# A Mamba block with experts: dt taken from x_proj's rows, a second SBUF tile for dA, and the statistics of x on ScalarE

### What is the reference?

```python
xn = _layernorm(x, axis=-1)                      # eps 1e-5
# Mamba: 512 inner channels, 16 states
xs, z = split(xn @ in_proj_w.T)
xs = silu(causal_conv4(xs) + conv_b)
dt_r, Bm, Cm = split(xs @ x_proj_w.T, [16, 16, 16])
dt = softplus(dt_r @ dt_proj_w.T + dt_proj_b)
h_t = exp(dt_t * A) * h_{t-1} + dt_t * Bm_t * xs_t   # 16 states a channel, in order of time
y = (sum_n h * Cm + D * xs) * silu(z)
h = _ln(y @ out_proj_w.T + xn, ln1_w, ln1_b)     # eps 1e-12
h = _ln(leaky(h @ ffn_w1 + ffn_b1) @ ffn_w2 + ffn_b2 + h, ln2_w, ln2_b)
# experts: softmax over the best 2 of 8
logits = xn/|xn| @ c_norm.T + xn @ w_route.T
e = sum_e gate_e * (gelu(xn @ w1_e + b1_e) @ w2_e + b2_e)
out = x + h + e
```

### Which lines change?

`dtrT`, the copy of x_proj's first 16 rows with a row of ones, is gone: `brows` has 128 rows, zero but for x_proj's 48 and a row of ones at row 64, and the weights of dt are padded to match, so that dt's product runs over 128 rows. The gates' product with the experts' bias is padded in the same way. The `stir` products between the first chunk's dt products are gone. A second slot in each chunk takes dA from SBUF. From the third chunk on, the mean of x is summed by a Copy on ScalarE and its variance by a Square, and GpSimd works out the scale from the sums; the first two chunks keep VectorE's statistics. Many slot numbers move by one to four.

```diff
-        wdt_s = sb("wdt_s", [DTR + 1, DI])
+        wdt_s = sb("wdt_s", [P, DI])
-        brows = sb("brows", [XW, T])
-        dtrT = sb("dtrT", [DTR + 1, T])
+        brows = sb("brows", [P, T])
-        own = [sb(f"own{i}", [P, T]) for i in range(1)]
+        own = [sb(f"own{i}", [P, T]) for i in range(2)]
...
-        S_INP, S_DT, S_SOFT, S_SKIP = (5, 9, 16, 23), (36, 38, 39, 41), 44, (43, 46, 48, 50)
-        S_GT, S_GELU = (21, 24), 25
-        S_OWN = tuple(S_GELU + LA + 1 + i for i in range(1))
-        S_YT, S_OUT, S_F1, S_F2 = (6, 8, 14, 17), (11, 12, 20, 22), (36, 39, 40, 42), (44, 46, 49, 51)
-        S_M1, S_GATE, S_M2 = (5, 8, 10, 12, 13, 15, 17, 18), (27, 33, 31, 38, 40, 41, 44, 49), (52, 53, 56, 58, 60, 62, 64, 66)
+        S_INP, S_DT, S_SOFT, S_SKIP = (5, 9, 16, 23), (35, 38, 39, 41), 44, (43, 46, 48, 50)
+        S_GT, S_GELU = (23, 25), 25
+        S_OWN = tuple(S_GELU + LA + 1 + i for i in range(2))
+        S_YT, S_OUT, S_F1, S_F2 = (6, 7, 15, 17), (11, 9, 20, 22), (36, 37, 40, 42), (44, 46, 48, 51)
+        S_M1, S_GATE, S_M2 = (5, 7, 10, 12, 13, 15, 17, 18), (27, 31, 32, 37, 37, 40, 46, 51), (53, 52, 56, 58, 61, 63, 65, 66)
...
-            return 24 if c == 1 else 0
+            return 22 if c == 1 else 0
...
 # SyncE: the load of x
-                    yield STEPS * (c - 2) + 49
+                    yield STEPS * (c - 2) + 48
 # TensorE: dt
-                    pe.matmul(side_bank(c, g)[:, :], wdt_s[:, g * P:(g + 1) * P], dtrT[:, :],
+                    pe.matmul(side_bank(c, g)[:, :], wdt_s[:, g * P:(g + 1) * P], brows[:, :],
                               start=True, stop=True).then_inc(s_dtmm, 1)
-                    if c == 0:
-                        stir(4)
 # VectorE: statistics of x
-                for r in range(2):
-                    yield at - 8 + r - early(c)
-                    w.wait_ge(s_x[b], 16 * (c // 3 + 1))
+                if c < 2:
+                    yield at - 8 - early(c)
+                    w.wait_ge(s_x[b], 16)
...
 # ScalarE: statistics of x
+                if c > 1:
+                    yield at - 16
+                    w.wait_ge(s_x[b], 16 * (c // 3 + 1))
+                    w.wait_ge(s_prers, 6 * c)
+                    for j in range(J):
+                        t = act.activation(xn[b][:, j, :], xn[b][:, j, :], ACT.Copy, accum_out=pre_sum[:, j:j + 1])
+                    t.then_inc(s_presum, 1)
+                    yield at - 12
+                    w.wait_ge(s_presum, c - 1)
+                    w.wait_ge(s_prers, 6 * c + 1)
+                    w.wait_ge(s_scan, STEPS * (c - 2) + S_OWN[-1] + 1)
+                    for j in range(J):
+                        t = act.activation(own[j // 2][:, j % 2 * DM:(j % 2 + 1) * DM], xn[b][:, j, :], ACT.Square,
+                                           bias=pre_nm[:, j:j + 1], accum_out=pre_sq[:, j:j + 1])
+                    t.then_inc(s_presq, 1)
...
-                yield at + 34
+                yield at + 33
...
-                act.activation(dtrT[0:DTR, :], pre_ps[0:DTR, :], ACT.Copy).then_inc(s_dtr, 1)
...
-                act.activation(brows[:, :], pre_ps[0:XW, :], ACT.Copy).then_inc(s_brows, 1)
+                act.activation(brows[0:XW, :], pre_ps[0:XW, :], ACT.Copy).then_inc(s_brows, 1)
...
 # GpSimd: the scale of x
-                yield at - 6 - early(c)
-                w.wait_ge(s_prest, 2 * (c + 1))
+                if c > 1:
+                    yield at - 15
+                    w.wait_ge(s_presum, c - 1)
+                    w.wait_ge(s_presq, c - 2)
+                    pool.tensor_scalar(pre_nm[:, :], pre_sum[:, :], -1.0 / DM, 1.0, ALU.mult, ALU.mult).then_inc(s_prers, 1)
+                yield at - 5 - early(c)
...
+                if c > 1:
+                    w.wait_ge(s_presq, c - 1)
+                    pool.tensor_scalar(pre_ve[:, :], pre_sq[:, :], 1.0 / DM, 1e-5, ALU.mult, ALU.add).then_inc(s_prers, 1)
...
```

More of the change, by code:

```diff
@@ L13 @@
 P = 128
+ONES = 64
 NEVER = 1 << 30
@@ L41, in build_block @@
 def build_block(nc: bass.Bass, x, win, wconv, bconv, wx, wdt, alog, dvec, wout, fb2, ln1_rows, f1, fb1, f2,
-                ln2, ln2_b, m1, mb1, m2, mb2, cent, wroute, ident_in, out):
+                ln2, m1, mb1, m2, mb2, cent, wroute, ident_in, out):
     B, L, DM = x.shape
@@ L47, in build_block @@
     DC = wconv.shape[2]
-    DTR = wdt.shape[0] - 1
     DS = alog.shape[2]
-    XW = DTR + 2 * DS
+    XW = wx.shape[2]
+    DTR = XW - 2 * DS
     F = f1.shape[2] // P
@@ L93, in build_block @@
         mb1_s = sb("mb1_s", [P, E])
-        mb2_s = sb("mb2_s", [E + 1, DM])
+        mb2_s = sb("mb2_s", [P, DM])
         wrc_s = sb("wrc_s", [P, K, 2 * E])
@@ L125, in build_block @@
         grow = [sb(f"grow{i}", [P, T]) for i in range(2)]
-        gTf = sb("gTf", [E + 1, T])
+        gTf = sb("gTf", [P, T])
         pre_st, pre_mv = sb("pre_st", [P, J, 6]), sb("pre_mv", [P, J, 2])
-        pre_ve, pre_rs, pre_mr, pre_q = (sb(n, [P, J]) for n in ("pre_ve", "pre_rs", "pre_mr", "pre_q"))
+        pre_ve, pre_rs, pre_mr, pre_q, pre_sum, pre_nm, pre_sq = (
+            sb(n, [P, J]) for n in ("pre_ve", "pre_rs", "pre_mr", "pre_q", "pre_sum", "pre_nm", "pre_sq"))
         post_st, post_mv = sb("post_st", [P, J, 6]), sb("post_mv", [P, J, 2])
@@ L154, in build_block @@
         s_grow = [sem(f"grow{i}") for i in range(2)]
-        N_WFIRST, N_WREST = 9 * 16, 10 * 16
+        N_WFIRST, N_WREST = 9 * 16, 9 * 16
         s_ms, s_neg, s_css, s_csn, s_csp, s_nega, s_dskip, s_wrc = (
             sem(n) for n in ("ms", "neg", "css", "csn", "csp", "nega", "dskip", "wrc"))
-        N_MS = 3
+        N_MS = 5
         s_bu, s_dA, s_scan, s_carry, s_hT, s_sum, s_term, s_added = (
             sem(n) for n in ("bu", "dA", "scan", "carry", "hT", "sum", "term", "added"))
-        (s_prest, s_prers, s_xn, s_tr, s_xnT, s_rtmm, s_glog, s_pad, s_inp, s_xpad, s_tap, s_conv,
-         s_xs, s_xpmm, s_cT, s_btr, s_dtr, s_brows, s_xsk, s_dtmm, s_dtraw, s_skip, s_yin,
+        (s_prest, s_presum, s_presq, s_prers, s_xn, s_tr, s_xnT, s_rtmm, s_glog, s_pad, s_inp, s_xpad, s_tap, s_conv,
+         s_xs, s_xpmm, s_cT, s_btr, s_brows, s_xsk, s_dtmm, s_dtraw, s_skip, s_yin,
          s_dt, s_u) = (sem(n) for n in (
-             "prest", "prers", "xn", "tr", "xnT", "rtmm", "glog", "pad", "inp", "xpad", "tap", "conv",
-             "xs", "xpmm", "cT", "btr", "dtr", "brows", "xsk", "dtmm", "dtraw", "skip", "yin",
+             "prest", "presum", "presq", "prers", "xn", "tr", "xnT", "rtmm", "glog", "pad", "inp", "xpad", "tap", "conv",
+             "xs", "xpmm", "cT", "btr", "brows", "xsk", "dtmm", "dtraw", "skip", "yin",
              "dt", "u"))
@@ L310, in rest @@
                 yield -1
-                for dst, src in ((mb1_s[:, :], mb1), (mb2_s[0:E, :], mb2),
+                for dst, src in ((mb1_s[:, :], mb1), (mb2_s[:, :], mb2),
                                  (wout_s[:, :, :], wout), (fb2_s[:, :], fb2), (f1_s[:, :, :], f1), (fb1_s[:, :], fb1),
-                                 (f2_s[:, :, :], f2), (ln1_col[:, :, :], ln1_rows), (ln2_s[:, :], ln2),
-                                 (mb2_s[E:E + 1, :], ln2_b)):
+                                 (f2_s[:, :, :], f2), (ln1_col[:, :, :], ln1_rows), (ln2_s[:, :], ln2)):
                     eng.dma_start(dst, src).then_inc(s_wrest, 16)
@@ L443, in pre @@
                     else:
-                        w.wait_ge(s_dtr, c + 1)
                         w.wait_ge(s_brows, c + 1)
-                    pe.matmul(side_bank(c, g)[:, :], wdt_s[:, g * P:(g + 1) * P], dtrT[:, :],
+                    pe.matmul(side_bank(c, g)[:, :], wdt_s[:, g * P:(g + 1) * P], brows[:, :],
                               start=True, stop=True).then_inc(s_dtmm, 1)
-                    if c == 0:
-                        stir(4)
                 for j in range(J):
@@ L473, in pre @@
                 for j in range(J):
-                    t = pe.transpose(pre_ps[:, j * XW:(j + 1) * XW], brows[:, j * P:(j + 1) * P], ident[0:XW, 0:XW])
+                    t = pe.transpose(pre_ps[:, j * XW:(j + 1) * XW], brows[0:XW, j * P:(j + 1) * P], ident[0:XW, 0:XW])
                 t.then_inc(s_btr, 1)
@@ L654, in pre @@
                 b, p, at = c % 3, c % 2, STEPS * (c - 1)
-                for r in range(2):
-                    yield at - 8 + r - early(c)
-                    w.wait_ge(s_x[b], 16 * (c // 3 + 1))
+                if c < 2:
+                    yield at - 8 - early(c)
+                    w.wait_ge(s_x[b], 16)
                     w.wait_ge(s_prest, 2 * c)
-                    for j in (2 * r, 2 * r + 1):
+                    for j in range(J):
                         t = dve.bn_stats(pre_st[:, j, :], xn[b][:, j, :])
-                t.then_inc(s_prest, 1)
-                yield at - 6 - early(c)
[L663 to L667, removed]
+                    t.then_inc(s_prest, 1)
+                    w.wait_ge(s_prest, 2 * c + 1)
+                    w.wait_ge(s_prers, 6 * c)
```

(73 more changed lines are left out.)

### Where does the old version spend its time?

One profiled execution on the slowest core, in us unless ns is written; L12 is line 12 of the kernel. 1 busy time (PEld: TensorE's weight loads), 2 busy tenths in 40 slices (PEclk: granted clock), 3 DMA queues, 4 the chain that ended last, 5 costly groups with the idle time before them and its releaser, 6 DMA issues.

```text
span 2240.7 us, 29286 instructions
## 1 busy us (share of the span) xinstructions
PE 1978.8 (88%) x9542; PEld 1330.7 (59%) x9542; DVE 2111.9 (94%) x2813; ACT 1512.2 (67%) x2199; POOL 1833.6 (82%) x1508
## 2 busy tenths in 40 slices
PE   7789897998989899898998989899898989989796
PEld 5356474765647466564765647566564755647564
DVE  4899999999999999999999999999999999999992
ACT  6656867667686766867667676766867667685641
POOL 3687888978889788988889889797888978888871
PEclk8879999999999999999999999999999999999898
DMA  4211312222122222312122122222212122121210
GB/s 146 62 57 43 85 52 59 71 67 86 53 76 71 61 68 64 88 52 63 61 71 81 57 73 69 62 71 64 84 52 72 54 74 76 59 76 58 66 51 10
DMA packets 103643, 149.50 MB, mean 67 GB/s; under 512 B 10914, under 2 KB 53427, under 8 KB 103364
## 3 DMA queue, kind: packets, MB, share of 16 engines
q1 hardware_dynamic: 103492, 147.64, 21.9%
HBM read 138.43 MB, written 9.18 MB: 66 GB/s over the span
## 4 chain that ended last, share of the span: by engine, by line
DVE 36%; PE 30%; ACT 16%; issue 13%; POOL 4%; DVEq 0%; DMA 0%; POOLq 0%; SPq 0%
DVE hrows L616 18%; DVE y L628 13%; PE hT L374 6%; PE side_ps L544 5%; ACT dA_ps L796 4%; PE moe_ps L592 4%; PE pre_ps L446 3%; PE side_ps L553 2%; DVE pre_ps L692 2%; POOL bu L975 2%; PE side_ps L489 2%; ACT hid L961 2%; ACT L796 2%; ACT dt L876 1%; PE pre_ps L463 1%
## 5 line engine op out<-in xcount | busy, mean ns | idle before, releaser
L975 POOL TENSOR_TENSOR bu<-xs,bbc 128x1024 f32<-128x1024 f32 x512 | 1206.1, 2361 | 129.2 <-DVE hrows L616 88.2
L796 ACT ACTIVATE dA_ps<-dt,alog_s 128x512 f32<-128x512 f32 x1008 | 687.6, 688 | 560.4 <-DVE hrows L616 557.7
L374 PE MATMUL hT<-ident,hrows 128*128 128x128 f32 x4096 | 631.6, 286 | 153.6 <-DVE y L628 151.0
L374 PEld LDWEIGHTS hT<-ident,hrows 128*128 128x128 f32 x4096 | 493.6, 146 | 431.0 <-DVE y L628 165.2
L628 DVE SCALAR_TENSOR_TENSOR y<-hT,cT,y 128x512 f32<-128x512 f32 x960 | 702.1, 731 | 36.3 <-PE hT L374 33.3
L616 DVE TENSOR_TENSOR_SCAN hrows<-dA_ps,carry,bu 128x512 f32<-128x512 f32 x504 | 640.2, 1274 | 6.1 <-ACT dA_ps L796 4.6
L616 DVE TENSOR_TENSOR_SCAN hrows<-dA_ps,bu 128x512 f32<-128x512 f32 x504 | 609.8, 1215 | 12.4 <-ACT dA_ps L796 12.4
L571 PE MATMUL moe_ps<-xnT,m1w 128*128 128x512 f32 x512 | 248.2, 608 | 25.4 <-ACT hid L948 25.1
L592 PE MATMUL moe_ps<-m2w,hid 128*128 128x256 f32 x1024 | 250.3, 388 | 0.0
L592 PEld LDWEIGHTS moe_ps<-m2w,hid 128*128 128x128 f32 x1024 | 186.4, 191 | 49.1 <-issue 28.9
L1121 POOL TENSOR_TENSOR hid<-hid,grow 128x512 f32<-128x512 f32 x128 | 168.6, 1328 | 0.0
(11 more groups left out here) (182 smaller groups left out, 2373.5 us busy)
## 6 DMA issues: line engine op xcount, KB each, us to landing
bbc<-b_rows SPq DMA_DIRECT2D x256, 256.0 KB, 3.3
grow<-g_rows SPq DMA_DIRECT2D x128, 256.0 KB, 3.7
m1w<-in_m SPq DMA_DIRECT2D x128, 128.0 KB, 2.0
xn<-in_x SPq DMA_DIRECT2D x16, 512.0 KB, 5.3
xres<-in_x SPq DMA_DIRECT2D x16, 512.0 KB, 4.9
out_y<-hres SPq DMA_DIRECT2D x15, 512.0 KB, 3.7
win_s<-in_win SPq DMA_DIRECT2D x1, 1024.0 KB
f_s<-in_f SPq DMA_DIRECT2D x2, 512.0 KB
```

Source lines behind the costliest of these rows:

```text
L374: t = pe.transpose(hT[i % NHT][:, g * P:(g + 1) * P], hrows[:, (q * G + g) % NH, j * P:(j + 1) * P], ident[:, :])
L796: act.activation(dA_tile(s), dt[c % 2][:, g, :], ACT.Exp, scale=nega[:, g, n:n + 1]).then_inc(s_dA, 1)
L975: pool.tensor_tensor(bu[i % NBU][:, :, :], xs[c % 2][:, 2 * half:2 * half + 2, :], bbc[q % NBB][:, :].unsqueeze(1).to_broadcast([P, 2, T]) ...
```

### How fast was the old version?

| | before |
|---|---|
| median of three runs | 2243.6 us |
| profiled execution, its own time | 2242.46 us |
| span in its profile | 2240.7 us |
| VectorE busy | 2111.9 us, 94% |
| TensorE busy | 1978.8 us, 88% |
| GpSimd busy | 1833.6 us, 82% |
| ScalarE busy | 1512.2 us, 67% |
| mean granted TensorE clock | 0.947 |

### What was expected?

The prediction took VectorE's queue to bound the steady chunks and summed 2243.6 - 32 + 11 - 4 - 1 to about 2218 us, shaded to 2220. Its range was 2202 to 2241 us, with faster at 0.82.

### Faster or slower?

Run time went down by 1.7%.

The changed kernel took 2203.76 us (median of four runs, 2203.69 to 2205.25), against 2243.96 us before: ratio 0.9827, 95% interval 0.981 to 0.9844, 40.2 us less. The prediction said 2220 us.

The account below looks back on a forecast made before the run.

Parts of the forecast that it names:

- VectorE sets the pace in the steady chunks.: Steady chunks: VectorE, busy 131.07 us of 134, sets the pace ahead of TensorE's 121.59; what leaves its queue shortens the chunk.
- Eight statistics off VectorE: 32 us.: From the third chunk on, four bn_stats and four bn_aggr leave VectorE: 2.30 us a chunk, 32.2 us over 14 chunks.
- Given back through late dA: Steady chunks: ScalarE's added passes make scans wait and normalisation follows a longer exchange, costing 0.8 us a chunk, 11 us in all.
- The later chunks' dt and gate products: 1 us.: Later chunks: shorter dt and gate products are on TensorE, not on VectorE's queue, so they save only 1 us.
- The first chunk: 4 us.: Start: no stirring, 128-row dt products and a dropped copy save 4 us of about 8, since ScalarE's work then binds.

### Why was the prediction right in direction and off in size and place?

The time fell, as forecast, by 40 us instead of 24; 2203.8 us lies just inside the lower end of the range. The main cause is a limit that the prediction did not see. In the last 24 of a chunk's 64 slots (each has one scan on VectorE) TensorE was full, busy 50.20 of 50.35 us, and the gain comes from shortening its row and VectorE's there together, and from the slot numbers. Each was undone by itself in the changed kernel: the short products put back cost 26.6 us, the statistics put back on VectorE 20.5 us, the old slot numbers 12.9 us. In the same chunk of each kernel these last 24 slots took 47.4 us in the changed kernel and 48.9, 48.5 and 48.9 us with the three undone. The three costs add up to 60, not 40. That fits a stretch that lasts as long as the longer of two rows: with the statistics put back VectorE filled it (48.03 of 48.48 us), with the short products put back TensorE did (48.78 of 48.88), so undoing one loses part of what the other gave.

That the time stayed in the range is in part luck. The statistics were put at 32 us less 11 for waits, 21 us net, and undoing them cost 20.5; but neither of the two terms came as it was written, and the move by itself gave nothing.

- **"VectorE sets the pace in the steady chunks."** It fits slots 0 to 39 (VectorE busy 81.03 of 82.32 us, TensorE 70.06), which the change hardly touched. Wrong of slots 40 to 63, where the gain was made (50.35 to 47.43 us) and TensorE was the full engine. The prediction read shares over a whole chunk, 131 of 134 us against 122, and the chunk has two parts. The Trainium skill, page Perfetto Trace Analysis, section Optimization Strategy, says that kernels may have several regimes between which the most contended engine changes; these two stretches agree.
- **Eight statistics off VectorE: 32 us.** With only this moved on the kernel before, the time was 2242.7 against 2242.4 us: nothing. VectorE's busy time in the late slots fell by 1.25 us a chunk, and its waits for TensorE's transposes of the scan's results rose from 12.8 to 26.2 us (from 300 to 1900 us). Once TensorE's products were shorter the move was worth 14.1 us under the old slot numbers (2230.7 to 2216.6) and 20.5 us under the new ones. Even there the mean durations overprice it: 2.30 us a chunk by durations, 1.5 (20.5 over 14 chunks) as measured. That the eight overlap their neighbours fits the 1.25 us by which the busy time fell.
- **Given back through late dA (the scan's factors, made by ScalarE) and a later normalisation: 11 us.** This did not come. With the statistics alone moved, VectorE's waits on dA stayed at 10.7 us (10.9 before; 300 to 1900 us). They are 0.4 us in the changed kernel, but that is the second SBUF slot: without it they are 12.3. The normalisation stood 6.5 us for GpSimd in the whole run, before and after. But ScalarE's room is narrow, and its edge is elsewhere: with its passes doubled the kernel took 2228.7 us, since the passes then held up a copy of y, TensorE stood 1.26 us for it, and VectorE waited 1.17 us for TensorE.
- **The later chunks' dt and gate products: 1 us.** This is the step that failed most. They were put down as "on TensorE, not on the queue", and putting the short ones back into the changed kernel costs 26.6 us. With the old slot numbers and the statistics still on VectorE, the padded products, with the stirring gone and the second SBUF slot, gave 11.6 us (2242.3 to 2230.7). A 9-row pair cost 0.29 us more than the padded one, a 17-row pair 0.19 us (1.05 against 0.86); there are eight such pairs a chunk, five of them in the chunk shown in the part where TensorE is full. The Trainium skill, page TensorE: Matmul & The Clock Gate, section Why this matters for your kernels, has a single product of 32 rows take the same time as one of 128. Here products of 9 and 17 rows in float32, standing between products of 128 rows, took longer, and for these the measurement decides.
- **The slot numbers.** They had no term; the changed kernel with the old ones took 2216.6 us, 12.9 more. With the old numbers TensorE had 48.42 us of work in the last 24 slots, with the new ones 47.18. Some of its work now runs before slot 40, where it is not full: one feed-forward product ran 0.9 us past that point.
- **A second slot a chunk that takes dA from SBUF.** It had no term either, and no gain is measured: with one such slot the changed kernel took 2202.5 us, with an interval that overlaps that of 2203.8. The second slot takes VectorE's waits on dA from 12.3 to 0.4 us (300 to 1900 us), and the scans that read SBUF become longer (medians 1.74 and 1.43 us against 1.22 and 1.28).
- **The first chunk: 4 us.** The second chunk's first scan starts 3.1 us earlier (178.15 against 181.25 us), so the size is near, but by luck. The first scan starts 5.8 us earlier (37.17 against 43.00), more than forecast. By slot 40 of the first chunk all of this is lost and 1.7 us more (131.44 against 129.71 us). The slots behind it, 40 to 63, then took 46.7 us instead of 51.5. The term also set 2.00 us for a 17-row pair of the first chunk against 0.86 us for a 128-row pair. The two stood at different granted clocks, 0.50 and 1.00; in the steady chunks, at 1.00, the same pairs took 1.05 and 0.86 us.

The start of the first chunk in the traces. Stretches of the kernel before (length, then busy time of TensorE, its weight loads, VectorE, ScalarE, GpSimd, TensorE's clock, DMA share, GB/s):

```profile
33.00:39.00 6.00, 6.00 (x13) 2.53 (x13) 1.29 (x2) 2.16 (x4) 2.34 (x1) 0.50 0.97 318
...
45.00:50.00 5.00, 3.22 (x28) 2.67 (x27) 3.43 (x6) 3.52 (x7) 4.34 (x4) 1.00 0.55 187
```

and of the changed kernel:

```profile
33.00:39.00 6.00, 0.85 (x8) 0.66 (x7) 4.71 (x4) 5.97 (x11) 4.77 (x3) 0.99 1.02 347
39.00:45.00 6.00, 4.21 (x19) 3.37 (x20) 3.15 (x5) 2.84 (x6) 4.24 (x3) 0.50 1.10 357
45.00:50.00 5.00, 5.00 (x25) 5.00 (x25) 2.98 (x3) 3.44 (x6) 2.27 (x1) 0.50 0.47 161
50.00:55.00 5.00, 5.00 (x22) 4.51 (x22) 1.75 (x4) 0.13 (x1) 0.70 (x4) 0.50 0.00 2
```

The chain of waits there, in the changed kernel (start us, length us, what):

```profile
46.80 3.23 PE moe_ps L409 x16
50.03 3.41 PE pre_ps L409 x16
...
59.15 0.75 DVE y L625
```

and before:

```profile
50.07 1.69 PE moe_ps L409 x16
51.77 1.79 PE pre_ps L409 x16
...
59.63 0.75 DVE y L628
```

Both kernels have a time at the lower clock (0.50, or 1.2 GHz), and it lies on other work. Before, it ran from about 30 to 43 us, with TensorE busy throughout from 33 to 39 us on the dt products and the stirring, and the clock was back at 1.00 by 45 us. In the changed kernel TensorE works 0.85 of 6 us from 33 to 39 us, still at 0.99, and then the clock is 0.50 until about 56 us, with TensorE busy without a gap from 45 us on. So the routing products now run at the lower clock: they take 6.6 us where they took 3.5, and the same sum of y starts only 0.5 us earlier. Whether the missing stirring moved the low clock was not tried by itself.

### What carries over to other kernels?

Cut a steady period at the slots where the busy engine changes before pricing a change: an engine that looks second over the whole period can be full in a part of it, and shortening the other engine there buys only waits. Where two engines fill the same stretch, shorten both, and expect the parts to be worth more together than the sum of their trials alone: here nothing and about 12 us by themselves, about 26 us together. An engine with nearly a third of its time free can still have no room at the slot that is chosen for it.

### What did the runs show of the hardware?

In float32, between products of 128 rows, a product over 9 or 17 rows is slower than the same product padded with zeros to 128: by 0.29 us for a pair over 9 rows with the eight products behind it, and by 0.19 us for a pair over 17 rows, from start to start. The Trainium skill, page TensorEngine Tiling (Array Packing), section Key Properties, says that changing the tiling mode drains TensorE. That would fit a cost that falls partly on the next products, but no run here shows that the mode is what changed.

A scan whose two inputs both lie in SBUF can run longer beside GpSimd. In the changed kernel, VectorE at the two SBUF slots of one chunk:

```profile
898.16 1.22 DVE L613 TENSOR_TENSOR_SCAN hrows<-own,bu 128x512 f32<-128x512 f32 x1
899.29 0.73 DVE L625 SCALAR_TENSOR_TENSOR y<-hT,cT,y 128x512 f32<-128x512 f32 x1
899.94 1.74 DVE L613 TENSOR_TENSOR_SCAN hrows<-own,bu 128x512 f32<-128x512 f32 x1
```

and GpSimd:

```profile
899.33 1.27 POOL L1154 TENSOR_TENSOR hid<-hid,grow 128x512 f32<-128x512 f32 x1
900.56 3.28 POOL L987 TENSOR_TENSOR bu<-xs,bbc 128x1024 f32<-128x1024 f32 x1
...
903.93 2.36 POOL L987 TENSOR_TENSOR bu<-xs,bbc 128x1024 f32<-128x1024 f32 x1
```

The second scan takes 1.74 us for 1.22, and the GpSimd product that overlaps it 3.28 us for 2.36. The Trainium skill, page SBUF — State Buffer, section Summary: rules for kernel authors, says that of a VectorE instruction with two SBUF inputs and a GpSimd instruction that reads SBUF, the second to issue is blocked until the first finishes. The trace agrees with that in size: the scan starts 0.66 us before GpSimd's product `hid` ends and is 0.52 us longer, and the product `bu` starts 1.12 us before that scan ends and is 0.92 us longer.
